# Routing products padded with zero rows to 128, and more filler products on TensorE

## What was changed

`b2_sb`, `picked_diag` and `denseT` are given 128 partitions. GpSimd clears them first, and the products that read them take all 128 rows instead of 64 (`spread`) or 8 (`first_bias2`). WARM[2] goes from 1 to 4 and WARM[3] from 1 to 3; WARM[4] goes from 0 to 1 and is used at two places; a new place with one filler follows the last transposes of xl. That is 9 fillers in the routing instead of 2. Two of the routing products, of r1 with rt and the transpose of rt, keep their 64 rows.

```diff
-WARM = (9, 11, 1, 1, 0)
+WARM = (9, 11, 4, 3, 1, 1)
...
-        b2_sb = sb("b2_sb", [E, D])
+        b2_sb = sb("b2_sb", [P, D])
...
-        picked_diag = sb("picked_diag", [GRAPHS, 2 * TOP, GRAPHS])
+        picked_diag = sb("picked_diag", [P, 2 * TOP, GRAPHS])
...
-        denseT = sb("denseT", [E, GRAPHS])
+        denseT = sb("denseT", [P, GRAPHS])
...
-            sp.dma_start(b2_sb[:, :], b2).then_inc(late_w_in, 16)
+            sp.wait_ge(rows_cleared, 1)
+            sp.dma_start(b2_sb[0:E, :], b2).then_inc(late_w_in, 16)
...
+            nc.gpsimd.memset(b2_sb[:, :], 0.0).then_inc(rows_cleared, 1)
...
             for s in range(-2, GROUPS + 3):
                 step(0, s)
+            nc.gpsimd.memset(picked_diag[:, :, :], 0.0).then_inc(rows_cleared, 1)
+            nc.gpsimd.memset(denseT[:, :], 0.0).then_inc(rows_cleared, 1)
...
+            dve.wait_ge(rows_cleared, 3)
...
             transposes(b_t, last_xl, xlT_in_psum)
+            keep_busy(b_p, WARM[5])
             pe.wait_ge(route_dve, 3)
...
-                nc.tensor.matmul(dst[:, 0:TOP * GRAPHS], ones[0:GRAPHS, 0:P],
+                nc.tensor.matmul(dst[:, 0:TOP * GRAPHS], ones[:, 0:P],
...
             spread(b_w, TOP, 12)
             keep_busy(b_p, WARM[3])
             spread(b_t, 0, 18)
+            keep_busy(b_p, WARM[4])
             pe.wait_ge(route_dve, 21)
             nc.tensor.transpose(b_s[0:E, 0:GRAPHS], rt[:, 12, :],
                                 ident[0:GRAPHS, 0:GRAPHS]).then_inc(route_pe, 1)
             keep_busy(b_p, WARM[4])
...
-                                          denseT[:, j:j + 1].broadcast_to([E, P]), b2_sb[:, :],
+                                          denseT[:, j:j + 1].broadcast_to([P, P]), b2_sb[:, :],
```

More of the change, by code:

```diff
@@ L208, in build @@
         first_picked = sem("first_picked")
+        rows_cleared = sem("rows_cleared")
         w1_moved = [sem(f"w1_moved{j}") for j in range(PICKS)]
@@ L750, in _ @@
             dve.wait_ge(ident_ready, 1)
+            dve.wait_ge(rows_cleared, 3)
             def diagonal(lo):
                 return vec.tensor_tensor(
-                    picked_diag[:, lo:lo + TOP, :], repeat(ident[0:GRAPHS, 0:GRAPHS], TOP),
+                    picked_diag[0:GRAPHS, lo:lo + TOP, :], repeat(ident[0:GRAPHS, 0:GRAPHS], TOP),
                     picked[:, lo:lo + TOP].unsqueeze(2).broadcast_to([GRAPHS, TOP, GRAPHS]),
@@ L781, in _ @@
             dve.wait_ge(route_pe, 5)
-            vec.tensor_copy(denseT[:, :], b_s[0:E, 0:GRAPHS]).then_inc(route_dve, 1)
+            vec.tensor_copy(denseT[0:E, :], b_s[0:E, 0:GRAPHS]).then_inc(route_dve, 1)
             dve.wait_ge(route_pe, 6)
```

## The computation

```python
x = x + gnn(layernorm(x), adj)        # 64 graphs, 128 x 128 each
xl = layernorm(x)
logits = mean(xl, axis=1) @ Wr + br   # (64, 8)
rw = softmax(logits)
expected = rw.sum(axis=0) * 128
scale = where(expected > capacity, capacity / expected, 1.0)
rw = softmax(rw * scale)
top_w, top_i = top_k(rw, 2); top_w = softmax(top_w)
h = gelu(xl @ W1[e] + b1[e]); y = h @ W2[e] + b2[e]   # two experts a graph
x = x + layernorm(sum_e w_e * y_e + xl) * gamma + beta
```

## Where the time went without the edit

| | |
|---|---|
| median of 3 runs | 270.11 us (269.83 to 270.11) |
| profiled execution | 271.76 us, span 270.0 us |
| mean granted TensorE clock | 0.963 of full |
| TensorE busy | 250.2 us (93%) |
| VectorE, ScalarE, GpSimd busy | 204.7, 178.4, 173.4 us |

### Its profile

The page is one execution under the profiler, slowest core; times in us unless marked ns, Lnnn a source line. Parts: engine busy times, 40 slices in busy tenths (PEclk is TensorE's granted clock), DMA queues, the critical chain, the costliest instruction groups (busy, mean ns, idle before and its releaser), DMA issues.

```text
span 270.0 us, 6674 instructions
## 1 busy us (share of the span) xinstructions
PE 250.2 (93%) x1774; PEld 214.6 (80%) x1774; DVE 204.7 (76%) x883; ACT 178.4 (66%) x556; POOL 173.4 (64%) x312
## 2 busy tenths in 40 slices
PE   8699999999999999998869999999999999999980
PEld 6267766677667777767738999999999999999980
DVE  2346767888777776666661299999999999999995
ACT  1258888888888898887161666666666666666640
POOL 6877598888888898545501156666666666666653
PEclk9899999999999999999965899999999999999997
DMA  6732325242432211391103666677677767777112
GB/s 193 192 92 68 114 78 156 80 151 84 130 105 81 72 62 66 90 316 60 65 30 111 212 212 210 217 240 245 206 232 239 233 220 224 228 227 238 50 41 79
DMA packets 50331, 40.15 MB, mean 149 GB/s; under 512 B 3691, under 2 KB 45766, under 8 KB 50294
## 3 DMA queue, kind: packets, MB, share of 16 engines
q1 hardware_dynamic: 48000, 35.77, 41.9%
q10 hardware_dynamic: 2198, 3.75, 5.6%
q0 software_dynamic: 96, 0.20, 0.2%
HBM read 14.90 MB, written 4.23 MB: 71 GB/s over the span
## 4 chain that ended last, share of the span: by engine, by line
PE 68%; ACT 16%; issue 6%; DVE 4%; POOL 3%; DMA 1%; POOLq 0%; ACTq 0%; DVEq 0%
ACT prob L482 10%; PE bank_q L1041 6%; PE bank_k L1041 6%; PE bank_p L1041 6%; PE bank_k L960 5%; PE bank_v L1052 5%; PE bank_q L960 5%; PE bank_w L1052 5%; PE bank_y L1041 5%; PE bank_y L914 5%; PE bank_s L1052 5%; PE bank_t L1052 5%; ACT bank_y L491 4%; PE bank_p L906 4%; PE bank_t L906 3%
## 5 line engine op out<-in xcount | busy, mean ns | idle before, releaser
L834 DVE SCALAR_TENSOR_TENSOR x_res<-xl_res,rstd,x_res 128x128 f32<-128x128 f32 x64 | 35.8, 594 | 1.0 <-POOL rstd L442 0.8
L439 POOL TENSOR_SCALAR z_var<-mv 128x2 f32<-128x2 f32 (+1 forms) x33 | 6.5, 198 | 43.0 <-DVE mv L819 43.0
L652 DVE TENSOR_TENSOR x_res<-x_res,bank_y 128x512 f32<-128x512 f32 x16 | 11.0, 687 | 24.5 <-ACT bank_y L491 24.5
L377 POOL TENSOR_SCALAR xn<-x_res,neg_mean,rstd 128x128 f32<-128x128 f32 x64 | 28.0, 456 | 0.5
L394 POOL TENSOR_TENSOR rstd<-ln_var,neg_half 128x8 f32<-128x8 f32 (+1 forms) x21 | 28.4, 1350 | 0.0
L431 POOL TENSOR_TENSOR x_res<-x_res,beta_bc 128x512 f32<-128x512 f32 x16 | 21.6, 1351 | 9.6 <-DVE w_bc L779 9.6
L377 POOL TENSOR_SCALAR xl<-x_res,neg_mean,rstd 128x128 f32<-128x128 f32 x60 | 26.3, 453 | 1.6
L577 ACT ACTIVATE hT<-bank_k,w_pick 128x128 f32<-128x128 f32 x64 | 18.3, 369 | 13.1 <-PE bank_k L1041 13.1
L427 POOL TENSOR_TENSOR xl_res<-xl_res,b2bc 128x512 f32<-128x512 f32 x15 | 20.3, 1354 | 9.2 <-DMA b2bc<-bias_scratch 9.2
L577 ACT ACTIVATE hT<-bank_q,w_pick 128x128 f32<-128x128 f32 x64 | 18.3, 369 | 11.9 <-PE bank_q L1041 11.9
L577 ACT ACTIVATE hT<-bank_y,w_pick 128x128 f32<-128x128 f32 x64 | 18.3, 369 | 10.5 <-PE bank_y L1041 10.5
(11 more groups left out here) (126 smaller groups left out, 699.2 us busy)
## 6 DMA issues: line engine op xcount, KB each, us to landing
w_pick<-w_sb SPq DMA_DIRECT2D x124, 129.0 KB, 2.5
x_res<-in_x SPq DMA_DIRECT2D x16, 256.0 KB, 3.3
adj_sb<-in_adj SPq DMA_DIRECT2D x16, 256.0 KB, 3.0
xl_res<-xl SPq DMA_DIRECT2D x16, 256.0 KB, 2.3
out<-x_res SPq DMA_DIRECT2D x15, 256.0 KB, 3.9
b2bc<-bias_scratch ACTq DMA_DIRECT2D x14, 256.0 KB, 3.6
w_sb<-in_L_ffn_W SPq DMA_DIRECT2D x1, 1024.0 KB, 6.1
b2bc<-bias_scratch SPq DMA_DIRECT2D x1, 256.0 KB, 3.6
```

The costliest lines, as they stand in the source:

```text
L377: op = nc.gpsimd.tensor_scalar(dst[:, j * D:(j + 1) * D], graph(x_res, g * G + j), neg_mean[:, par, at:at + 1], rstd[:, par, at:at + 1], A ...
L834: vec.scalar_tensor_tensor(graph(x_res, b), graph(xl_res, b), rstd[:, b // G % 2, b % G:b % G + 1], graph(x_res, b), ALU.mult, ALU.add).th ...
```

## Measured

The edit saved 1.2% of the run time.

The changed kernel takes 266.64 us (median of four runs, 266.31 to 268.29) where the kernel before takes 270.11 us (269.83 to 271.15). The ratio is 0.988, 95% interval 0.985 to 0.991: 3.5 us less. The profiled execution took 266.45 us, span 264.6 us, mean granted clock 0.989. TensorE has 1790 product instructions in place of 1774: sixteen more, which are eight fillers of two instructions each. The routing thus has ten fillers where it had two, not the nine of the description above.

A forecast was written before the change was run, and what follows sets the result against it. Bound by a serial routing chain, then from 142.05 us by TensorE alone at reduced clock. Full clock saves 4.5 us, 0.3 us allowed for weight-copy waits, fillers in idle time: net about 4.0 us, 266.2 us, range 265.2 to 268.6.

The forecast's parts named there:

- The price of the slow stretch: From first hidden product to bank_y's: 9.38 us at half clock becomes 4.9 us at full clock, 4.5 us less.
- Products of few rows count for little with the clock: TensorE behind the routing: products of 8 rows barely raise the clock, which rises after some 4 us of 128-row products.
- Padding rows does not lengthen a product: Spread and bias products, padded to 128 rows: each product takes no longer than with fewer rows.
- The fall put down to the gap at 137 to 138 us: In the routing, TensorE's clock falls during a gap where it was busy for 0.02 us of one.
- The count of the fillers: In the routing: seven more fillers at 0.43 us each, 3.0 us in all.
- They fit into idle time: Added fillers take TensorE's idle time: 0.47 us before the second product, 1.51 us and the wait after, about 1.3 us.
- The start of the first hidden product slips by up to 0.6 us: Start at 142.05 us hangs on ScalarE's copies behind its table load; it stays or slips by up to 0.6 us.
- the strongest rival: Clock falls anyway; later fillers at 0.87 us each delay the first hidden product some 3 us: 272.5 us; slower overall 0.05.
- 0.3 us for waits for weight copies: Weight copies issued after the bias copy get less lead; 0.3 us of waits allowed.

## Afterwards

### Why the prediction was right, and where its steps missed

The main cause is TensorE's granted clock behind the routing. In the kernel before it was 0.50 from 137.2 to 150.9 us, while TensorE ran back to back from 142.05 us on; after the change it is 1.00 there. The stretch from the first hidden product to the fourth (the one on bank_y) shrinks from 9.38 to 5.02 us, which is 4.4 us. About 0.5 us goes back to a wait for weight copies. It is the added fillers that keep the clock: with them alone the same stretch took 5.20 us. The medians give 3.5 us in all, from 270.11 to 266.64 us (ratio 0.988, 0.985 to 0.991). The prediction was 266.2 us in a range of 265.2 to 268.6.

- **The price of the slow stretch: held.** The prediction took 4.9 us at full clock for the 9.38 us, so 4.5 us less; measured were 5.02 us and 4.36 us less.
- **Products of few rows count for little with the clock: held for the chip, but this change did not need it.** With the bias products issued six times over, one execution each, TensorE was busy without a gap in both versions; with 8 rows the clock fell to 0.50 at 147.6 us amid them, with 128 rows it stayed at 1.00, and the stretch differed by 3.2 us (12.67 against 9.49). The Trainium skill, "TensorE: Matmul & The Clock Gate", section "What's actually happening", has the clock set by how busy the engine has been recently. The busy share was 1.00 in both versions, so a profile's busy share isn't enough to tell, and by this measurement the rows of a product belong to what counts. In the changed kernel, though, the bias products last only 1.2 us: with the fillers in place and 8 rows the clock stayed at 1.00 behind them, in both profiles.
- **Both parts of the change contribute.** With the padding alone the kernel took 268.84 us (ratio 0.9956, 0.9939 to 0.9972): the clock still fell, but was back 3.9 us after the first hidden product in place of 8.8. With the fillers alone it took 268.3 us (0.9941, 0.9919 to 0.9963) and, in a second set, 268.57 us (0.9921, 0.9894 to 0.9948), where the whole change ran beside it in 267.44 us (0.9894, 0.9855 to 0.9933). So the fillers prevent or shorten the slow stretch, and most of the gain is theirs. The padding shortens a slow stretch that has begun; beside the fillers it moved no clock (mean 0.988 with and without it), and its gain there is another one, as follows.
- **"Padding rows does not lengthen a product": true, but it missed a gain.** The prediction put the padding's own effect on a product's time at nothing. At full clock the step from a product of 64 or 8 rows to the next of 128 rows is 0.1 us longer (0.42 against 0.33 us behind the spread, 1.08 against 0.99 us behind the bias products). With the fillers in place the padding saves 0.5 to 0.7 us up to the fourth hidden product, without the clock. The same page of the Trainium skill says in "Why this matters for your kernels" that a single product of 32 rows takes as long as one of 128. The trace agrees for the product itself, by the ends that the profile models (0.49 us for the spread with 128 rows, 0.48 with 64), and the extra time shows only in the steps behind it.
- **The fall put down to the gap at 137 to 138 us: wrong.** The clock was at half from 137.2 us on, 0.2 us after the gap of 1.51 us had begun at 137.0, so nearly all of the gap came after the fall. With the padding alone the clock fell at 133.9 us, and in four profiles with all fillers at 133.7 to 134.5 us. The routing ahead of these points is thin (eight instructions of one column each, waits of up to 0.63 us), and that this brings the clock down is the likely reading, not shown by a run of its own. The fall at 137.2 us came 5.0 us behind the last transposes, and the first of the added fillers starts 3.2 us behind them, so fillers could prevent it; for a fall at 133.7 us none stands early enough. That the clock never fell there in the changed kernel's first profile was in part luck: in four of the six profiles with all fillers it fell, and was back by 138 us. The gain held all the same, as it needs the full clock only from the first hidden product on.
- **The count of the fillers: wrong.** Seven more were summed, 3.0 us; there are eight (ten in place of two, not nine), 3.4 us at 0.43 us each. They fit into idle time all the same: the first hidden product came 9.61 us behind the last transposes, 9.81 before.
- **The start of the first hidden product slips by up to 0.6 us: too small for some executions.** Where the clock fell at 133.8 us, the slip was 10.62 - 9.81 = 0.8 us. This is the way named as the strongest rival, in which the clock falls anyway and slow fillers push the expert layer back by 3 us, for 272.5 us. Its first half happened, its price did not: the fillers kept TensorE at work, the clock was back at 137.1 us, and only the first two groups of fillers ran slow (1.06 us in place of 0.60, 2.88 in place of 1.99). That execution took 267.82 us.
- **0.3 us for waits for weight copies: undersized.** TensorE now reaches the fifth to eighth graph sooner (the fourth hidden product began 6.2 us earlier), while their copies are still issued only behind the bias result, which came only 3.1 us earlier (the first of them was issued at 143.17 us in place of 146.24). In the changed kernel's profile the hidden product of the seventh graph waited until 151.05 us, 0.45 us behind its turn (the stage before began at 149.70, and a stage takes 0.90 us); with the fillers alone, 0.6 and 1.2 us in one execution. That the median came out 0.4 us above the prediction fits such waits and slips, but is less than the scatter between executions (266.31 to 268.29 us), and no run splits it up.

The profiles of the two kernels alone would have overstated the gain: they differ by 5.4 us of span, of which 1.64 us had arisen before the routing began, most of it from 10.9 to 14.4 us, where the clock was at half in the profiled execution of the kernel before and in no other profile.

### What to carry to other kernels

Price a stretch of slow clock by how long the engine runs back to back at half clock before it recovers, not by the gaps ahead of it: here 8.8 us of unbroken work at half clock cost 4.4 us. Compare the time of the fall with that of a gap before calling the gap the cause: here nearly all of a gap of 1.5 us came after it. Fill the gaps on a serial chain with products of full height in time that TensorE would wait anyway, and pad short products with zero rows where their duration doesn't grow, above all when they stand between the fall and the recovery. Then look at what the faster engine runs into next, here the weight copies.

### What the runs showed of the hardware that was not expected

- The granted clock fell from 1.00 to 0.50 at 147.6 us, 5 us into an unbroken run of 8-row products with a busy share of 1.00; the same instructions with 120 zero rows added kept it at 1.00 (one execution each). Rows of zeros counted as rows there.
- Going from products of few rows back to 128 costs some 0.1 us at the step to the next product at full clock: 0.42 against 0.33 us and 1.08 against 0.99 us. The step behind that was longer too, 1.00 against 0.89 us.
- The point at which the clock falls is not tied to the program: 137.2 us in the profile before, 133.9 us with the padding alone, none there with the fillers alone, and 133.8 us in another execution of the same kernel. The Trainium skill, "TensorE: Matmul & The Clock Gate", section "What's actually happening", says of the clock's rise that its point varies from run to run, since the chip's watch on activity runs freely and isn't reset when a kernel starts. The traces agree that the point varies, here that of the fall; none of them shows the reason.
